# Column sums of a first layer in two steps, the first of them on GpSimd

## What was changed

From group 2 (`FOLDED`) on, GpSimd adds the two halves of the 64 channels of `A` into a new tile `FOLD` (128 x 1024), and VectorE reduces `FOLD` (32 channels) in place of `A` (64). In the loop over the groups from 2 on, VectorE runs `both_channels` ahead of `column_sums`. GpSimd's remaining squares of half a group stand between its folds.

```diff
+FOLDED = 2
...
+        FOLD = sb("FOLD", [P, CHUNK // 2])
...
-            for ch in range(ACT_WHOLE, NCH):
+            def fold(ch):
+
+                pool.wait_ge(sem("a_ready"), ch + 1)
+                if ch > FOLDED:
+                    pool.wait_ge(sem("csum_ready"), ch)
+                nc.gpsimd.tensor_tensor(FOLD[:, :].rearrange("p (b k c) -> p b k c", b=XCH, k=WB), A(ch)[:, :, :, 0:C // 2],
+                                        A(ch)[:, :, :, C // 2:C], ALU.add).then_inc(sem("folded"), 1)
+
+            for ch in range(ACT_WHOLE, FOLDED + 3):
                 half_squares(ch)
+            for ch in range(FOLDED, NCH):
+                fold(ch)
+                if ch + 3 < NCH:
+                    half_squares(ch + 3)
...
-                nc.vector.tensor_reduce(csum, A(ch), AX.X, ALU.add).then_inc(sem("csum_ready"), 1)
+                if ch >= FOLDED:
+                    dve.wait_ge(sem("folded"), ch - FOLDED + 1)
+                v = FOLD[:, :].rearrange("p (b k c) -> p b k c", b=XCH, k=WB) if ch >= FOLDED else A(ch)
+                nc.vector.tensor_reduce(csum, v, AX.X, ALU.add).then_inc(sem("csum_ready"), 1)
...
                 mean_sums(ch)
+                both_channels(ch)
                 column_sums(ch)
                 normalised_sums(ch)
-                both_channels(ch)
```

## What the kernel has to compute

```python
def _L0_conv_ref(A, P1, P3, gamma, beta, permutation_size1, permutation_size2, BATCH_SIZE):
    A1 = jnp.einsum('noi,bint->bont', P1, A)
    A3 = jnp.einsum('noi,bin->bon', P3, A.mean(-1))
    x = A1 + 0.1 * A3[..., None]
    x = jax.nn.relu(x)
    mean = x.mean(axis=(0, 2, 3), keepdims=True)
    var = x.var(axis=(0, 2, 3), keepdims=True)
    xn = (x - mean) * jax.lax.rsqrt(var + BN_EPS)
    return xn * gamma[None, :, None, None] + beta[None, :, None, None]
...
x = x + _L0_conv_ref(_gn(x), ...)     # x: (32, 32, 32, 64), _gn: group norm of 32 groups
```

## The kernel as it stood

| what | value |
| --- | --- |
| time, median of 3 runs | 240.69 us (240.53 to 241.39) |
| the profiled execution's own time | 240.29 us |
| its span, slowest core | 238.7 us (cores: 234.5 to 238.7) |
| busy share over the span | PE 87%, DVE 66%, ACT 56%, POOL 12% |
| scaling of group 6 on VectorE | 62.14 to 64.42 us |
| column sums of group 6, then `SUMA` | 65.33 to 67.60, 67.84 to 68.06 us |
| column sums of group 7, then `SUMA` | 71.36 to 73.64, 73.88 to 74.09 us |
| last main matmuls start (wait for ScalarE's ReLU) | 75.76 us |
| granted TensorE clock, 65.2 to 68.2 us | 1.00 |
| granted TensorE clock, 69.9 to 73.4 us | 0.58 |

### Profiler output for the unedited kernel

How to read it: one execution, slowest core, us unless ns; L and a number is a source line. 1 busy time by engine, 2 the same in 40 slices (tenths; PEclk the granted TensorE clock), 3 DMA queues, 4 the chain that set the end, 5 groups by cost and what they waited for, 6 DMA issues and landing times.

```text
span 238.7 us, 6554 instructions; the slowest of 8 cores (234.5 to 238.7 us)
## 1 busy us (share of the span) xinstructions
PE 207.8 (87%) x2626; PEld 130.3 (55%) x2626; DVE 158.5 (66%) x266; ACT 134.8 (56%) x190; POOL 27.9 (12%) x25
## 2 busy tenths in 40 slices
PE   6998798998958887999999979889979989999991
PEld 6764454545535664236542435453369979994430
DVE  2258959998997456573177988956792356896443
ACT  2156559986776675685446430012699999313362
POOL 0000303345000000000000020000810000002032
PEclk9999999999988998899999899999999999999998
DMA  4997414497000000000009950000000991000013
GB/s 73 350 315 251 147 58 159 154 281 253 3 4 0 3 1 0 0 3 5 3 25 335 314 211 0 3 0 0 0 3 10 316 337 50 3 0 0 0 44 132
DMA packets 3772, 22.96 MB, mean 96 GB/s; under 512 B 544, under 2 KB 800, under 8 KB 2080
## 3 DMA queue, kind: packets, MB, share of 16 engines
q1 hardware_dynamic: 3744, 22.56, 29.1%
HBM read 21.51 MB, written 1.05 MB: 94 GB/s over the span
## 4 chain that ended last, share of the span: by engine, by line
PE 49%; DVE 16%; ACT 12%; issue 10%; DMA 8%; POOL 1%; DVEq 1%; ACTq 0%; SPq 0%; POOLq 0%
PE ps L1016 49%; DMA BANDS<-band 5%; DMA WORK<-xall 3%; ACT WORK L375 2%; ACT WORK L478 2%; ACT R L401 2%; DVE WORK L633 1%; DVE st L763 1%; POOL gm L341 1%; ACT R L473 1%; DVE WORK L789 1%; DVE PAIRS L615 1%; DVE CSUM L665 1%; DVE R L940 1%; DVE WORK L923 1%
## 5 line engine op out<-in xcount | busy, mean ns | idle before, releaser
L1016 PE MATMUL ps<-WORK,WT 64*64 64x512 f32 (+1 forms) x256 | 44.3, 623 | 3.6 <-ACT WORK L478 2.0
L478 ACT ACTIVATE WORK<-ps,BC 128x1024 f32<-128x1024 f32 x24 | 26.1, 1113 | 22.7 <-PE ps L1016 22.6
L1016 PE MATMUL ps<-BANDS 128*64 128x128 f32 x576 | 34.6, 279 | 2.7 <-DVE BANDS L929 1.5
L1016 PEld LDWEIGHTS ps<-BANDS 128*64 128x64 f32 x576 | 33.7, 178 | 4.3 <-issue 4.3
L1016 PEld LDWEIGHTS ps<-WORK,WT 64*64 64x64 f32 (+1 forms) x256 | 13.4, 143 | 24.8 <-issue 24.5
L1016 PE MATMUL ps<-WT,KC 128*128 128x256 f32 x88 | 22.7, 406 | 0.0
L633 DVE TENSOR_TENSOR WORK<-WORK,R 128x2048 f32<-128x2048 f32 x8 | 18.3, 2286 | 1.9 <-ACT R L391 1.9
L552 ACT ACTIVATE BANDS<-ps 64x512 f32<-64x512 f32 x32 | 19.2, 600 | 0.3
L1016 PE MATMUL ps<-WORK,P 64*64 64x256 f32 x256 | 17.3, 404 | 2.3 <-ACT R L401 1.2
L1016 PEld LDWEIGHTS ps<-WT,KC 128*128 128x128 f32 x88 | 16.8, 200 | 3.6 <-issue 1.4
L665 DVE TENSOR_REDUCE CSUM<-WORK 128x32 f32<-128x2048 f32 x8 | 18.2, 2276 | 0.0
(11 more groups left out here) (151 smaller groups left out, 303.8 us busy)
## 6 DMA issues: line engine op xcount, KB each, us to landing
WORK<-xall SPq DMA_DIRECT2D x7, 1024.0 KB, 6.9
BANDS<-band SPq DMA_DIRECT2D x1, 3072.0 KB, 19.3
BANDS<-band SPq DMA_DIRECT2D x1, 2560.0 KB, 12.8
BANDS<-band SPq DMA_DIRECT2D x1, 2048.0 KB, 9.8
BANDS<-band SPq DMA_DIRECT2D x1, 1536.0 KB, 11.4
WT<-wmats SPq DMA_DIRECT2D x1, 1344.0 KB, 13.3
WORK<-xall SPq DMA_DIRECT2D x2, 512.0 KB, 7.1
XOWN<-xown SPq DMA_DIRECT2D x1, 1024.0 KB, 10.7
```

Of the source, the lines that this page charges most:

```text
L478: nc.scalar.activation(dst, unit(unit_of(job, s)), ACT.Silu, bias=BC[:, bias:bias + 1]).then_inc(out_of(job, s)[0], 1)
L1016: return nc.tensor.matmul(o, lhsT, rhs, start=start, stop=stop)
```

## Timing with the edit

The kernel now needs 1.4% more time.

| | before | after |
| --- | --- | --- |
| time, median (range) | 240.69 us (240.53 to 241.39) | 243.97 us (243.43 to 245.11) |
| span of the profiled slowest core | 238.7 us (core 7) | 242.8 us (core 3) |
| VectorE busy, in the whole span | 158.5 us | 163.7 us |
| GpSimd busy, in the whole span | 27.9 us | 42.3 us |

The ratio after to before is 1.0137, with a 95% interval of 1.0093 to 1.0181: the change costs 3.3 us. VectorE was given less to add up and became busier. The spans of the eight cores lay between 234.5 and 238.7 us before, and lie between 239.3 and 242.8 us after. A turn is the time from VectorE's scaling of one group to its scaling of the next.

The account below looks back on a forecast made before the run. TensorE was taken to bound the loop, except at the seventh group, where VectorE's reduction stands on the chain. Sums 0.4 us earlier there, with the last group's delay hidden, gave -0.4 us: 240.3 us, 239.0 to 241.4 for 8 in 10.

Parts of the forecast that it names:

- The loop is bound by TensorE: Middle of the first layer: 6.67 us of matmuls in a row per turn of about 6.9 us; shorter VectorE share gains nothing.
- VectorE should stand ready for group 6: Seventh group, first layer: scaling starts near 61.4 us instead of 62.14 and ends at 63.7.
- The fold takes about 2.1 us: GpSimd's addition of the two halves: 2.1 us, taken from its product of the same size, 1.89 us.
- The halved reduction takes 1.22 us: VectorE's reduction of 1,024 columns: 1.22 us, as another one of that size; the full one took 2.27 us.
- Scaling to sums in group 6: Seventh group: scaling from near 61.4 us, column sums at about 67.65 us, 0.4 us earlier than before.
- TensorE's wait for the sums of group 6 shrinks: Faster case, seventh group: TensorE's clock doesn't halve behind the shorter wait; up to 1.2 us come back, 239.3 us.
- In the last group the sums come some 0.4 us later: Last group: fold's latency delays sums some 0.4 us; TensorE has about 1.5 us there, as main matmuls wait for ScalarE.
- The slower case: TensorE idles about 1 us before the last group, slowing its main matmuls, or fold over 2.5 us paces turns; 241.9 us.

## Looking back

### Why the prediction was wrong

The main cause of the slowdown: GpSimd's fold, the new addition of two halves of a tile, reads SBUF for 2.36 us right after each scaling, and a VectorE instruction with two operands in SBUF doesn't get on beside it. The clamp, a small VectorE instruction that limits the next group's variances to zero and above, falls into this time and took up to 2.2 us in place of 0.29. With GpSimd writing constants for as long, and VectorE waiting for them just as before, the clamp took 0.29 us and the kernel 241.17 us instead of 243.97. With the fold added to the kernel before, and read by nobody, the kernel went from 240.79 to 247.71 us.

Point by point:

- *The loop is bound by TensorE, and VectorE is nearly as full, so a shorter VectorE share buys nothing there.* Right for the middle turns, and it is why a longer turn of VectorE shows at once: 6.89 us became 7.67 to 7.92 us, above TensorE's 6.9. In the first turn with a fold, where the clamp came only after the fold's end, the shorter share did buy 0.91 us (9.56 to 8.65 us).
- *With the earlier groups shortened VectorE should stand ready for group 6, whose scaling starts near 61.4 us instead of 62.14.* This is the step that failed. The prediction took every other VectorE instruction at its length of before, and put what the fold does to them at nothing. Counted from the scaling of group 1, the scaling of group 6 started at 40.27 us instead of 39.19: 1.08 us later and not 0.7 us earlier.
- *The fold takes about 2.1 us.* It took 2.36 us. The row for it was a product of a tile with itself, 1.89 us; the fold reads two halves in runs of 32 columns. 0.26 us, not the main thing.
- *The halved reduction takes 1.22 us.* Right, 1.21 us.
- *Scaling to sums in group 6 in 6.25 us* (5.92 us before). It took 7.15 us (62.73 to 69.88 us). With the clamp left out and the factors moved behind the sums, so that nothing was held beside the fold, it took 6.61 us (63.08 to 69.69 us).
- *TensorE's wait for the sums of group 6 shrinks from 2.42 us, perhaps enough to keep its clock up.* The other way: 3.83 us, and 1.17 us more from the low clock behind it. The prediction had seen that the clock hangs on this place, and it worked against the forecast.
- *In the last group the sums come some 0.4 us later, which a wait for ScalarE hides.* Counted from that group's scaling they came 1.19 us later (6.72 us instead of 5.53), since `both_channels`, the factors of the rows, was held by the last fold: 2.32 us instead of 0.48. It was hidden on core 3, the slowest: its last main matmuls again waited for ScalarE, 1.16 us.
- *The slower case: TensorE idles ahead of the last group and the low clock falls on its main matmuls, or a fold over 2.5 us paces every turn; 241.9 us.* The last main matmuls took their usual 1.96 us on all eight cores. The turn was indeed paced from the fold, but by what the fold holds up, and the price was 2 us too low.

The trace before held the hint. In the first layer GpSimd's product of 1.89 us ran only beside VectorE's reduction of one operand (50.62 to 52.89 us; product 50.85 to 52.74 us), as it waits for the sums of the means. And the fill of a tile by GpSimd ran beside two-operand instructions at their usual 0.21 and 0.48 us. A GpSimd instruction that reads SBUF beside a VectorE instruction of two SBUF operands stands in a later layer, with the roles exchanged (core 7 of the kernel before):

```profile
139.26 1.23 DVE L823 TENSOR_TENSOR XBS<-XBS,WORK 128x1024 f32<-128x1024 f32 x1
139.38 1.51 POOL L341 TENSOR_TENSOR gm<-gm,mhalf 128x1 f32<-128x1 f32 x1 [39.39 <-DVE gm L784]
```

GpSimd's power of a single column, which took 0.55 us in its five other executions, came 0.12 us after VectorE's product and took 1.51 us, until 0.40 us after the product's end. That row shows the price of the pair; the prediction didn't use it.

The Trainium skill, page "SBUF — State Buffer", section "Who interferes with whom", states that a VectorE instruction with two SBUF inputs contends with a GpSimd instruction that reads SBUF, and not with one that only writes it. The same section of the Trainium skill has it that the ports which the two share are an exclusive lock, and that the order of issue decides which of them blocks. The clamp agrees in every run that has it: held up to 2.2 us beside folds, 0.29 us beside fills. The prediction drew on no such rule.

Why nothing is gained even without the held clamp: with the fills VectorE's turn is 7.05 to 7.21 us, still over 6.89, since fill and short reduction (2.31 + 1.22 us) take longer, one after the other, than the long reduction did (2.28 us). The row factors of group 6, for which TensorE waits, start 44.34 us after the scaling of group 1 in the kernel before and 45.22 us with the fills (on cores where TensorE stood still nowhere without a named wait), and 47.45 us in the changed kernel: 0.9 us for the handover and 2.2 us for what the fold holds up. How a real fold would do with the clamp out of its way and the factors inside the wait wasn't tried.

### What to carry to other kernels

Before work is moved to GpSimd, list what VectorE runs in that time: in these runs instructions with two SBUF operands stood still until the reading GpSimd instruction ended (up to 2.32 us for a fold of 2.36), while reductions (2.27 us) and instructions with one operand in PSUM (0.29 us) ran on at their usual length. A GpSimd step belongs beside those, as this kernel's squares were placed before the change. And compare the step and what is left with what they replace end to end, as here 2.36 + 1.21 us with 2.28 us, unless the waiting engine has other work for the time.

### What the runs showed of the hardware

- The held clamp ends with the GpSimd instruction, whenever it started: in the changed kernel and in the kernel with the unread fold it came 0.29 to 1.69 us after the fold's start where it was held, and on all eight cores it then ended 0.14 to 0.16 us after the fold's end. The fold, which comes first, isn't slowed: 2.33 to 2.38 us, whether it held something or not. So the whole price falls on the small instruction that came second.
- Where GpSimd came second, it was GpSimd's that grew: its square in the changed kernel from 1.89 to 2.00 us (at 44.57 us, with `both_channels` running from 44.35 to 44.82 us). The squares hold in their turn: `SUMA`, the instruction that joins sums and means, which came 0.38 us ahead of a square's end (52.49 to 54.49 us), took 0.45 us instead of 0.22. That is most of the difference between turns of 7.92 and 7.67 us.
- A GpSimd fill holds something else up. In the changed kernel VectorE's scaling of weights by a constant (one operand, 384 columns) fell into the fill of the padded lines, which had moved there, and took 2.44 us, against 0.35 us before, while the two-operand `SUMA` 0.2 us earlier took its usual 0.22 us beside the same fill:

```profile
74.62 4.18 POOL L330 MEMSET BANDS<- 128x2432 f32 x2
...
76.33 0.22 DVE L692 SCALAR_TENSOR_TENSOR SUMA<-MEANS,CSUM 128x32 f32<-128x32 f32 x1 [0.24 <-DVE CSUM L683]
76.57 2.44 DVE L738 TENSOR_SCALAR WT<-WT 128x384 f32<-128x384 f32 x1
```

- On that core it cost nothing: the last of the tiles made from those weights was there at 80.47 us, and TensorE came to them at 82.38 us without a wait; on core 5 it waited 0.31 us. The Trainium skill, page "SBUF — State Buffer", section "Who interferes with whom", states that a `tensor_scalar` can enter a mode of two ports, and that VectorE in such a mode contends with GpSimd. The row agrees with that, though no view shows which mode it ran in.
